# One visit of the product with values per half group, between a tile's score and a transposition

### Which function is being tuned?

```python
q, k, v = (split_heads(x @ W + b) for W, b in ((Wq, bq), (Wk, bk), (Wv, bv)))   # 12 heads of 32
scores = einsum('bhqd,bhkd->bhqk', q, k) / sqrt(32) + beta * adj
scores = where(adj > 0, scores, -9e15)
probs  = softmax(scores, axis=-1)
out    = einsum('bhqk,bhkd->bhqd', probs, v)
x      = layernorm(x + out)
x      = layernorm(x + two_layer_graph_network(x, adj))
```

### What does the change do?

The four key tiles of a half group were spread over two tiles of the loop, two at 12 and two at 14 for the first half, two at 4 and two at 6 of the next group for the second. Now all four are computed at 14 and at 6, and they stand between the score of T and the transposition of T - 4, no longer behind it.

```diff
-    PE_PV = ((12, 14), (4, 6))
+    PE_PV = (14, 6)
...
+        def half_group(T):
+
+            G, t = divmod(T, SUBS)
+            for h, tile in enumerate(PE_PV):
+                if t == tile and G >= h:
+                    for m in range(NT):
+                        times_v(G - h, h, m)
+
         def share(T):
...
                 transpose_o(G - 1)
-            for h, tiles in enumerate(PE_PV):
-                if t in tiles and G >= h:
-                    first = tiles.index(t) * 2
-                    times_v(G - h, h, first)
-                    times_v(G - h, h, first + 1)
...
         for T in range(TILES):
             attention_scores(T)
+            half_group(T)
             if T >= HG:
                 transpose_p(T - HG)
             share(T)
```

### What did one profiled run look like?

How to read it: one execution, slowest core, us unless ns; L and a number is a source line. 1 busy time by engine, 2 the same in 40 slices (tenths; PEclk the granted TensorE clock), 3 DMA queues, 4 the chain that set the end, 5 groups by cost and what they waited for, 6 DMA issues and landing times.

```text
span 338.6 us, 5649 instructions; the slowest of 8 cores (335.7 to 338.6 us)
## 1 busy us (share of the span) xinstructions
PE 304.0 (90%) x1940; PEld 252.0 (74%) x1940; DVE 244.7 (72%) x575; ACT 188.3 (56%) x392; POOL 126.6 (37%) x132
## 2 busy tenths in 40 slices
PE   1678999999999979999999999999899999999940
PEld 0457867787777646677779879998699987989840
DVE  2788677878878787786747963578655684598696
ACT  4568977878868867787640544137411364033431
POOL 1027339940000910044041358833351051553555
PEclk9979999999999969999999999999999999999995
DMA  6673665694432249000019300200000000000022
GB/s 149 184 144 97 174 179 124 167 286 103 101 73 66 53 90 302 20 2 2 3 25 219 122 0 2 70 2 1 0 2 0 2 1 0 2 0 1 2 93 93
DMA packets 18140, 25.02 MB, mean 74 GB/s; under 512 B 3392, under 2 KB 11072, under 8 KB 18112
## 3 DMA queue, kind: packets, MB, share of 16 engines
q1 hardware_dynamic: 18112, 24.66, 28.0%
HBM read 14.95 MB, written 1.57 MB: 49 GB/s over the span
## 4 chain that ended last, share of the span: by engine, by line
PE 62%; DVE 16%; ACT 7%; issue 5%; DMA 4%; POOL 2%; SPq 2%; POOLq 0%; DVEq 0%; ACTq 0%
PE bank L624 11%; PE bank L475 11%; PE bank L693 7%; PE bank L491 7%; PE bank L442 6%; PE bank L468 6%; PE bank L649 6%; PE bank L675 4%; PE bank L449 3%; DVE e_row L1106 3%; DMA y<-in_Wv 2%; ACT e_row L830 2%; DMA x_raw<-in_xT 2%; SPq L388 1%; DVE sm L1000 1%
## 5 line engine op out<-in xcount | busy, mean ns | idle before, releaser
L1000 DVE CUSTOM_DVE_ANT_0 sm<-bank,bias 128x512 f32<-128x512 f32 x96 | 65.7, 686 | 26.6 <-PE bank L468 25.9
L785 ACT ACTIVATE sm<-sm,least 128x512 f32<-128x512 f32 x96 | 69.5, 724 | 12.2 <-DVE least L1000 11.8
L475 PE MATMUL bank<-ident,sm 128*128 128x128 f32 x384 | 59.1, 277 | 5.1 <-DVE pT L1009 4.4
L475 PEld LDWEIGHTS bank<-ident,sm 128*128 128x128 f32 x384 | 47.9, 143 | 16.9 <-issue 6.2
L468 PE MATMUL bank<-k_stack,q_stack 96*128 96x512 f32 x96 | 43.1, 449 | 5.0 <-DMA q_stack<-q_hi_part 5.0
L442 PE MATMUL bank<-xs,weights 128*128 128x512 f32 x108 | 35.1, 445 | 7.0 <-ACT xs L762 7.0
L793 ACT COPY pT<-bank 128x512 f32<-128x512 f32 x48 | 27.8, 580 | 18.5 <-PE bank L475 18.5
L1009 DVE COPY pT<-bank 128x512 f32<-128x512 f32 x48 | 32.9, 685 | 0.0
L624 PE MATMUL bank<-xs,weights 128*128 128x512 f32 x108 | 30.0, 410 | 1.4 <-DVE m_left L1077 1.4
L1366 POOL TENSOR_TENSOR weights<-x_raw,weights 128x1152 fp32r<-128x1152 f32 x3 | 8.0, 2667 | 61.9 <-ACT weights L803 61.9
L1402 POOL TENSOR_TENSOR e_part<-e_row,e_part 128x512 fp32r<-128x512 f32 x12 | 17.0, 1416 | 37.6 <-ACT e_part L835 37.6
(11 more groups left out here) (143 smaller groups left out, 579.5 us busy)
## 6 DMA issues: line engine op xcount, KB each, us to landing
q_stack<-q_hi_part SPq DMA_DIRECT2D x48, 64.0 KB, 2.0
k_stack<-k_hi_part SPq DMA_DIRECT2D x40, 64.0 KB, 2.4
aT<-in_adjT SPq DMA_DIRECT2D x2, 1024.0 KB, 8.2
x_raw<-in_xT SPq DMA_DIRECT2D x6, 256.0 KB, 5.4
y<-in_x SPq DMA_DIRECT2D x2, 768.0 KB, 8.2
q_stack<-q_lo_part SPq DMA_DIRECT2D x20, 64.0 KB, 2.1
bias<-in_adj SPq DMA_DIRECT2D x2, 512.0 KB, 7.6
bias<-in_adj SPq DMA_DIRECT2D x1, 1024.0 KB, 8.5
```

The costliest lines, as they stand in the source:

```text
L475: last = nc.tensor.transpose(ps_t[T % 2][:, m * P:(m + 1) * P], sm[:, T % RING, m * P:(m + 1) * P], ident[:, :])
L785: nc.scalar.activation(tile, tile, ACT.Exp, bias=least[:, T % RING:T % RING + 1], scale=-1.0, accum_out=sums[G % 2][:, n, j:j + 1]).then_i ...
L1000: nc.vector.tensor_tensor_reduce(out=sm[:, T % RING, :], in0=ps_s[T % 3][:, :], in1=bias[u][:, t // HG, :], scale=1.0, scalar=BIG, op0=ALU ...
```

### How long did it take before?

| what | before |
| --- | --- |
| median of 3 runs | 339.1 us (338.89 to 339.88) |
| profiled execution, its own time | 340.37 us |
| its span on the slowest core | 338.6 us (cores 335.7 to 338.6) |
| PE busy | 304.0 us, 90% |
| DVE busy | 244.7 us, 72% |
| ACT busy | 188.3 us, 56% |
| POOL busy | 126.6 us, 37% |
| granted clock, mean of a core | 0.972 to 0.981 |
| chain that ended last, by engine | PE 62%, DVE 16%, ACT 7%, issue 5%, DMA 4% |
| product with values, PE, 384 instructions | 26.5 us busy, 0.1 us idle before |

### What did the forecast say?

TensorE was taken to set the pace from 44 to 100 us, a chain through VectorE around 117 to 137 us. 339.1 - 3.1 (nine merged pairs) + 0.4 (place) = 336.4 us, 8 times in 10 between 334.9 and 338.4 us.

### What happened to the run time?

New time over old: 0.9946, so faster.

| what | before | after |
| --- | --- | --- |
| median | 339.1 us (338.58 to 340.4, 7 runs) | 337.46 us (336.6 to 338.09, 7 runs) |
| ratio, 95% interval | | 0.9946 [0.9932, 0.996] |
| profiled execution, its own time | 340.37 us | 337.15 us |
| its span, slowest core (all cores) | 338.6 us (335.7 to 338.6) | 335.4 us (333.2 to 335.4) |
| mean span of a core | 336.55 us (12 runs of a later series) | 334.46 us (7 runs) |

The median fell by 1.64 us; the ratio of 0.9946 stands for 0.54%. Forecast were 2.7 us less. The mean core gained 2.1 us.

What follows compares the result with a forecast made beforehand.

Steps and rivals of the forecast that it cites:

- What bounds the kernel there: From 44 to 100 us TensorE sets the pace, busy 55.57 of 56.00 us; around 117 to 137 us a chain through VectorE.
- The size of a merged pair: Two short visits cost 2.42 us, one long visit 2.08 us, so each merged pair returns 0.34 us of TensorE.
- How many pairs pay: Of eleven pairs, 3.7 us, nine pay 3.1 us; the pair at 123 and 128 us and its neighbour count as nothing.
- charge for the place: 0.4 us added for the visit's place ahead of the transposition, in the stretch of 117 to 137 us.
- The place ahead of the transposition: Transposition comes 1.87 us after its score; VectorE's copy and next masking wait, absorbed except 0.4 us at 117 to 137 us.
- The strongest way to the other side: After long visits TensorE waits eleven times, 5.5 us against 3.7 returned: 340.9 us; chance of slower by over 0.3%: 0.06.

### Why was the prediction right in direction and too large?

The forecast was 336.4 us, 2.7 us less than before, in a range of 334.9 to 338.4; measured were 337.46 us, 1.64 less, ratio 0.9946 [0.9932, 0.996].

**The main cause.** The kernel became faster because TensorE does the same matmuls in half as many visits: half a group's product with values took two visits before and takes one after, and each visit costs something besides its matmuls. A visit of 8, 16 and 32 matmul instructions lasts 0.57, 1.00 and 1.86 us to the start of what follows, which is 0.054 us for each instruction and 0.14 us once, and by estimate its tile grows by 0.14 to 0.21 us beyond that, for entering and leaving. Measured from score to score in a full stretch, half a group costs 3.04 us in four visits (a run made for it), 2.42 in two (before) and 2.00 in one (after). The run with four visits took 343.94 us, 1.43% more than before: the number of visits moves the time, with the matmuls unchanged. On cores whose clock stayed at full, the loop over the attention's 96 tiles, measured from the score of tile 12 to the start of the visit behind the loop, became 2.04 + 0.72 = 2.76 us shorter in tiles 12 to 60 and from tile 84 on, where TensorE sets the pace, and 0.29 us longer between them, together 2.47 us.

**What bounds the kernel there.** The forecast took TensorE as the pace from 44 to 100 us, and a looser stretch from 117 to 137 us. Both held: after, TensorE is busy 55.73 of 56 us in the first and 17.43 of 20 in the second.

**The size of a merged pair** was forecast as 2.42 - 2.08 = 0.34 us. Measured were 2.42 - 2.00 = 0.42 us in one place, and 0.35 to 0.39 us in the eight pairs that paid, each over the three tiles from the score of its first short visit's tile on. This step held.

**How many pairs pay** was forecast as nine of eleven, 3.1 us in all, by leaving two out in the loose stretch. Eight paid. Three, in tiles 60 to 79, together cost 0.29 us. Two of them saved 0.35 and 0.47 us over their own tiles, and TensorE lost as much right behind, where it waits for VectorE's copies (one such wait grew from 1.14 to 1.40 us). At the third, the short visit of tile 76 had filled a wait of TensorE: tile 77 took 1.47 us before and 2.25 after, with 0.49 us of waiting for VectorE. With these tiles as before and the rest merged the loop was 0.25 us shorter still, 129.04 us from score 12 to the last visit against 129.29.

The forecast's net of these terms and its charge for the place, 3.1 - 0.4 = 2.7 us, stands against 2.47 us measured on cores at full clock. That they lie so close is in part luck. The charge of 0.4 us was for the place, and there the place cost nothing: the stretch from score 60 to 84 took 37.44 us with the merged visit behind the transposition and 37.39 with it ahead. The 0.29 us are a cost of the merging.

**The place ahead of the transposition is the step that failed.** The forecast saw in the visit's place between a tile's score and the next transposition only a cost: the transposed tile comes late, VectorE's copy waits, "in the stretch of 117 to 137 us I charge 0.4 us". VectorE's wait ahead of its copies is there (13.8 us, none before), but it was traded for its wait ahead of masking (26.6 to 11.2 us). What the forecast missed is that merging by itself empties the tile that held the other short visit. TensorE then passes two tiles in 0.67 us each and has overtaken VectorE by the third. With the merged visit put behind the transposition, and nothing else changed, VectorE's waits were back ahead of masking (28.0 us, and 0.0 ahead of its copies), TensorE waited 0.51 us for a copy in two places in the full stretch, and the loop gained only 0.59 us instead of 2.47. The kernel took 339.92 us, ratio to before 1.0015 [1.0002, 1.0028]; this time holds a low clock on five of eight cores too, 1.5 to 1.8 us each, so the place is judged by the loop. One tile earlier, still behind the transposition, the wait was gone and the gain 2.02 us of 2.47 in the loop and 1.19 of 2.04 up to score 60 (338.01 us, 0.9965). The place is thus worth 1.9 us at tiles 14 and 6, because the visit comes there before the wait and covers it; most of that, but not all, a visit one tile earlier gives as well.

**What was not in the sum at all** is the granted clock. It stood in the row that the forecast quoted (0.83 from 117 to 137 us, on the slowest core before) but no term was given to it. After two waits of TensorE, 1.40 and 1.10 us, it fell to 0.50 on five of eight cores after, where it had been one before. On one of the five the long visit ran at it in full, 3.56 us instead of 1.93; that core took 130.90 us from score 12 to the last visit, where those at full clock took 129.3, and ended last. The one core before lost 1.8 us to such a fall and ended last too, so the falls do not explain why the gain fell short: this pair of executions gained 3.2 us of span (338.6 to 335.4). Over all runs the mean core gained 2.1 us and the timed slowest one 1.64, against 2.47 at full clock; where these 0.8 us went stays open, as only one execution of each kernel has a trace.

Why more cores fall after the change isn't settled either. The first of the two waits grew from 1.14 to 1.40 us; but all eight cores after had both waits at these lengths, and three kept full clock. With the visit behind the transposition one tile earlier the first wait was 1.35 us and only one core fell, and with the tiles from 60 to 79 as before it was 1.14 and three did. One execution of eight cores each can't tell it from chance.

**The strongest way to the other side**, eleven waits of 0.5 us for a mask or a copy, did not happen in the changed kernel. It is what happened in part when the visit stood behind the transposition: waits of 0.51 us in two places, and one of 1.07 us in the looser stretch, which cost nothing there.

### What carries over to other kernels?

When small matmuls in a column layout of their own are scattered through a full TensorE, count the visits as well as the matmuls: here each cost 0.3 to 0.4 us. Merging them also takes work out of the tile that held the other visit; look whether the engine then runs ahead of its partners, and put the merged piece in front of the wait that this makes. In a stretch where the engine waits already, leave the pieces scattered, for there they fill waits.

### What did the runs show of the hardware?

A fall of the granted clock did not need one long wait, and the same waits did not always bring it. On core 2 after, TensorE was busy 1.64 us of the 3 us from 116 to 119 us, with single waits of 1.40 and 1.10 us, and the clock was at 0.50 (1.2 GHz) from 119 to 125 us; it came back at the end of the long visit (0.89 in the window from 125 us), when TensorE had been busy throughout (3.00 of 3.00 us from 122 to 125). On core 6, with the same waits and 1.71 us busy in the same window, it stayed at 1.00. The Trainium skill, "TensorE: Matmul & The Clock Gate", section "What's actually happening", says that a monitor sets the array's clock by how busy the engine has lately been, 1.2 GHz when idle and 2.4 GHz when busy. This trace agrees in the two levels and in the return under work; as to the fall, it shows one core of two that differ little in their activity falling and the other not.

Splitting the same matmuls of 32-column tiles over more visits cost 0.31 us for each further visit from two to four and 0.42 us from one to two, with visits of 32, 16 and 8 instructions at 2.00, 1.21 and 0.76 us. What part of it is the load of the weights and what the change between two layouts, no run here separates.
